# A routed feed-forward, attention, and a second routed feed-forward in one kernel: the expert routing rewritten with other VectorE operations

**Trace summary.** The page is one execution under the profiler, slowest core; times in us unless marked ns, Lnnn a source line. Parts: engine busy times, 40 slices in busy tenths (PEclk is TensorE's granted clock), DMA queues, the critical chain, the costliest instruction groups (busy, mean ns, idle before and its releaser), DMA issues.

```text
span 582.1 us, 9090 instructions
## 1 busy us (share of the span) xinstructions
PE 515.6 (89%) x2794; PEld 374.6 (64%) x2795; DVE 298.0 (51%) x834; ACT 206.4 (35%) x371; POOL 208.3 (36%) x250
## 2 busy tenths in 40 slices
PE   0977799999999998999999999797679999999980
PEld 0655578888888775555555554365557888888870
DVE  3787797223444556546635356547861212344354
ACT  0336533333333435544653454131203232323230
POOL 5300267566666521001000000210124655766630
PEclk9988599999999999999999999988888999999996
DMA  8977345548686311101000000042004454878765
GB/s 256 305 260 258 122 141 170 172 151 265 197 306 191 124 37 36 29 10 37 1 1 0 1 2 0 5 176 104 6 21 143 152 173 146 279 263 292 246 217 216
DMA packets 35760, 80.21 MB, mean 138 GB/s; under 512 B 5916, under 2 KB 5932, under 8 KB 35730
## 3 DMA queue, kind: packets, MB, share of 16 engines
q0 software_dynamic: 12576, 37.36, 20.3%
q1 hardware_dynamic: 18930, 34.09, 17.0%
q10 hardware_dynamic: 4224, 8.39, 4.2%
HBM read 50.45 MB, written 33.03 MB: 143 GB/s over the span
## 4 chain that ended last, share of the span: by engine, by line
PE 78%; DVE 8%; DMA 5%; issue 5%; ACT 2%; POOL 1%; SPq 0%; POOLq 0%; ACTq 0%; DVEq 0%
PE bank L1013 13%; PE bank L1015 13%; PE bank L1014 12%; PE bank L1058 11%; PE bank L901 10%; PE bank L1044 4%; PE bank L1115 4%; PE bank L923 4%; PE bank L1070 2%; PE bank L1038 2%; DMA xres<-in_L_attn_x 2%; DMA fbuf<-xn_rows,row_int 1%; PE bank L907 1%; DMA fbuf<-y_rows 1%; ACT fbuf L495 1%
## 5 line engine op out<-in xcount | busy, mean ns | idle before, releaser
L1013 PE MATMUL bank<-w_hi,rbuf 128*128 x312 | 130.9, 420 | 0.2 <-DVE rbuf L764 0.2
L764 DVE TENSOR_TENSOR rbuf<-bank,rbuf 128x512 fp32r<-128x512 f32 x78 | 53.9, 691 | 145.7 <-ACT rbuf L449 145.7
L1015 PE MATMUL bank<-w_hi,rbuf 128*128 x312 | 123.9, 397 | 0.0
L1014 PE MATMUL bank<-w_lo,rbuf 128*128 x312 | 123.5, 396 | 0.0
L455 ACT COPY fbuf<-bank 128x512 f32<-128x512 f32 x78 | 45.8, 587 | 168.0 <-PE bank L1015 168.0
L901 PE MATMUL bank<-ident,fbuf 128*128 128x128 f32 x504 | 81.8, 290 | 25.0 <-DVE fbuf L549 21.6
L324 POOL DMA_INDIRECT fbuf<-xn_rows,row_int x78 | 77.9, 999 | 66.1 <-ACT fbuf L455 38.4
L330 POOL DMA_INDIRECT y_rows<-fbuf,row_int x78 | 87.7, 1124 | 37.9 <-issue 20.9
L901 PEld LDWEIGHTS bank<-ident,fbuf 128*128 128x128 f32 x504 | 62.9, 147 | 45.3 <-issue 24.3
L803 DVE TENSOR_REDUCE rmax<-bank 128x2 f32<-128x512 f32 x64 | 42.8, 689 | 68.3 <-PE bank L1044 68.2
L1058 PE MATMUL bank<-fbuf,vaug 128*32 128x256 f32 x256 | 66.8, 384 | 4.4 <-ACT fbuf L495 4.4
(11 more groups left out here) (144 smaller groups left out, 516.1 us busy)
## 6 DMA issues: line engine op xcount, KB each, us to landing
fbuf<-y_rows SPq DMA_DIRECT2D x44, 256.0 KB, 3.7
xn_rows<-fbuf SPq DMA_DIRECT2D x32, 256.0 KB, 2.2
w_raw<-in_L_ffn_expert_w ACTq DMA_DIRECT2D x8, 1024.0 KB, 7.2
xres<-in_L_attn_x SPq DMA_DIRECT2D x4, 1024.0 KB, 11.7
out<-xres SPq DMA_DIRECT2D x16, 256.0 KB, 4.2
o_t<-y_rows SPq DMA_DIRECT2D x12, 256.0 KB, 5.5
fbuf<-y_rows SPq DMA_DIRECT2D x4, 512.0 KB, 5.3
fbuf<-xn_rows,row_int POOLq DMA_INDIRECT x78, 3.5
```

The lines of the kernel that those rows point to most:

```text
L764: nc.vector.tensor_tensor(xt_lo[s], bank[s][:], xt_hi[s].bitcast(F32), ALU.subtract).then_inc(F[k]["lo"], 1)
L1013: nc.tensor.matmul(bank[U + s][:], xt_hi[s][:, cols], w_hi[:, w_cols(off, c)], start=(c == 0), stop=False)
L1014: nc.tensor.matmul(bank[U + s][:], xt_hi[s][:, cols], w_lo[:, w_cols(off, c)], start=False, stop=False)
L1015: mm = nc.tensor.matmul(bank[U + s][:], xt_lo[s][:, cols], w_hi[:, w_cols(off, c)], start=False, stop=(c == DC - 1))
```

**Starting point.**

- median of the runs: 584.14 us
- the profiled execution's own time: 583.78 us
- its span in the trace: 582.1 us
- TensorE (PE) busy: 515.6 us, 89%
- VectorE (DVE) busy: 298.0 us, 51%
- ScalarE (ACT) busy: 206.4 us, 35%
- GpSimd (POOL) busy: 208.3 us, 36%
- granted TensorE clock, mean: 0.95 of full
- chain that ended last, by engine: PE 78%, DVE 8%, DMA 5%, issue 5%

**Computes.**

```python
# x: (8, 256, 512) float32, that is 2,048 tokens of 512; 8 experts, two of them for each token
x = x + 0.5 * moe(layernorm(x))      # moe: logits = x @ gate_w; top 2 of 8; softmax of the two;
                                     #      sum of the two experts' products x @ expert_w[e]
x = x + attention(layernorm(x))      # 8 heads of 8, softmax(q @ k) / 8, projected back to 512
x = x + 0.5 * moe(layernorm(x))      # the same gate and the same experts again
```

**Patch.** In `choose`, the searches read the logits in PSUM and no copy is made; the indices are compared as integers without a cast. In `place`, the number of tiles of each expert comes from rounding by a large constant instead of 16 thresholds; the tile and the lane come from rounding as well, not from integer shifts; the product with the token number moves from GpSimd to VectorE, and `inverse` waits only for VectorE. `owners` is no longer called in `place`: all four calls stand in `end`, one ahead of the wait for `inverse`, three after the row numbers. In the first quarter two normalisations stand inside `place`, ahead of its updates. The rows for scattering are worked out after the first tile's `lo`, and ScalarE's exponential stands in the feed-forward's first round.

```diff
-BOTH_AT = QT * E * 2 + PQ + T * E + PQ * E
+BOTH_AT = QT * E + PQ + T * E + PQ * E
+ROUND = 1.5 * 2.0 ** 23
...
-        tile_no = sb("tile_no", [P, NT], F16)
+        tile_no = sb("tile_no", [P, NT + 1], F16)
...
-            const(nc.gpsimd.affine_select(out=before[:], in_=before[:], compare_op=ALU.is_gt, fill=0.0, base=0,
+            const(nc.gpsimd.affine_select(out=before[:], in_=before[:], compare_op=ALU.is_ge, fill=0.0, base=0,
...
-                nc.gpsimd.tensor_copy(tile_8, tile_no[:].unsqueeze(2).broadcast_to([P, NT, PQ])).then_inc(s_lanes, 1)
-                nc.gpsimd.tensor_copy(lane_8, lane[:].unsqueeze(2).broadcast_to([P, P, PQ])).then_inc(s_lanes, 1)
+                nc.gpsimd.tensor_scalar(tile_8, tile_no[:, 0:NT].unsqueeze(2).broadcast_to([P, NT, PQ]), 1.0, None,
+                                        ALU.add).then_inc(s_lanes, 1)
+                nc.gpsimd.tensor_scalar(lane_8, lane[:].unsqueeze(2).broadcast_to([P, P, PQ]), -63.5, None,
+                                        ALU.add).then_inc(s_lanes, 1)
...
-            def route(k, q):
-                S = R[k]
-                tk = token_no[:, q * QT:(q + 1) * QT, :].rearrange("p t j -> p (t j)").unsqueeze(1).broadcast_to([P, NT, PQ])
-                pool.wait_ge(S["same"], q + 1)
-                nc.gpsimd.tensor_tensor(spot[q % 2], spot[q % 2], tk, ALU.mult).then_inc(S["spot"], 1)
...
-                act.wait_ge(R[k]["wexp"], 1)
-                nc.scalar.activation(w_tok[:, 1, :], w_tok[:, 1, :], ACT.Exp).then_inc(R[k]["wexp"], 1)
...
                     for s in range(U):
+                        if first and s == U - 1:
+                            act.wait_ge(R[k]["wexp"], 1)
+                            nc.scalar.activation(w_tok[:, 1, :], w_tok[:, 1, :], ACT.Exp).then_inc(R[k]["wexp"], 1)
                         if not (last and s == U - 1):
...
                 normalised(2, 2, GR)
-                place(0)
-                normalised(3, 0, 2)
+                place(0, lambda: normalised(3, 0, 2))
...
-                        for v in (count[1], tiles[1], last[1], spare, base, ends[1]):
-                            go(nc.vector.memset(v, 0.0))
-                        go(nc.vector.memset(owner, 0.0))
-                    step(nc.vector.tensor_copy(logit, bank[7][:, q * QT * E:(q + 1) * QT * E].rearrange("p (t e) -> p t e", e=E)))
+                        for v, value in ((count[1], 63.5), (tiles[1], 0.0), (last[1], 0.0), (full, 64.5), (base, 63.5),
+                                         (bounds[:, 0, :], 0.0), (more, 0.0), (own, 0.0)):
+                            go(nc.vector.memset(v, value))
                     for b in range(QT):
-                        go(nc.vector.max(top[:, q * QT + b, :], logit[:, b, :]))
+                        t = q * QT + b
+                        go(nc.vector.max(top[:, t, :], bank[7][:, t * E:(t + 1) * E]))
                     done()
                     for b in range(QT):
-                        go(nc.vector.max_index(index[:, b * E:(b + 1) * E], top[:, q * QT + b, :], logit[:, b, :]))
+                        t = q * QT + b
+                        go(nc.vector.max_index(index[:, b * E:(b + 1) * E], top[:, t, :], bank[7][:, t * E:(t + 1) * E]))
                     done()
-                    step(nc.vector.tensor_copy(idx.rearrange("p (t j) -> p t j", j=TOPK),
-                                               index.rearrange("p (t e) -> p t e", e=E)[:, :, 0:TOPK]))
-                    step(nc.vector.tensor_tensor(mask, expert_no[:].unsqueeze(1).broadcast_to([P, PQ, E]),
-                                                 idx.unsqueeze(2).broadcast_to([P, PQ, E]), ALU.is_equal))
+                    chosen = index.rearrange("p (t e) -> p t e", e=E)[:, :, 0:TOPK]
                     pairs = mask.rearrange("p (t j) e -> p t j e", j=TOPK)
+                    step(nc.vector.tensor_tensor(pairs, expert_no[:].unsqueeze(1).unsqueeze(1).broadcast_to([P, QT, TOPK, E]),
+                                                 chosen.unsqueeze(3).broadcast_to([P, QT, TOPK, E]), ALU.is_equal))
                     nc.vector.tensor_tensor(both16[q % 2].rearrange("p (t e) -> p t e", e=E), pairs[:, :, 0], pairs[:, :, 1],
                                             ALU.add).then_inc(S["mask"], 1)
 
-                def place(q):
+                def place(q, between=None):
+
 
                     now, was = q % 2, 1 - q % 2
                     dve.wait_ge(S["pref"], q + 1)
                     pre = bank[6][:, 0:QT * E].rearrange("p (t e) -> p t e", e=E)
-                    go(nc.vector.tensor_tensor(enough, pre, over_t(spare), ALU.is_ge))
+                    begins, ends = bounds[:, q + 1, 0:E], bounds[:, q + 1, 1:E + 1]
                     go(nc.vector.tensor_tensor(rank, pre, over_t(base), ALU.add))
                     step(nc.vector.tensor_tensor(count[now], count[was], bank[6][:, QT * E:QT * E + E], ALU.add))
-                    step(nc.vector.tensor_tensor(above, count[now].unsqueeze(2).broadcast_to([P, E, T]),
-                                                 thresholds[:].unsqueeze(1).broadcast_to([P, E, T]), ALU.is_gt))
-                    step(nc.vector.tensor_reduce(tiles[now], above, AX.X, ALU.add))
-                    step(nc.vector.tensor_tensor(more, tiles[now], tiles[was], ALU.subtract))
-                    step(nc.vector.tensor_tensor_scan(ends[now], one_8[:], more, ends[was][:, E - 1:E], ALU.mult, ALU.add))
-                    step(nc.vector.tensor_tensor(begins, ends[now], more, ALU.subtract))
+                    go(nc.vector.tensor_scalar(rounded, count[now], 1.0 / P, ROUND, ALU.mult, ALU.add))
+                    step(nc.vector.tensor_tensor(enough, rank, over_t(full), ALU.is_ge))
+                    step(nc.vector.tensor_scalar(tiles[now], rounded, ROUND, 1.0, ALU.subtract, ALU.max))
+                    step(nc.vector.tensor_tensor(more[:, 1:E + 1], tiles[now], tiles[was], ALU.subtract))
+                    step(nc.vector.tensor_tensor_scan(bounds[:, q + 1, :], one_9[:], more, bounds[:, q, E:E + 1], ALU.mult, ALU.add))
                     step(nc.vector.tensor_tensor(opened, begins, last[was], ALU.subtract))
                     step(nc.vector.tensor_tensor(slot, enough, over_t(opened), ALU.mult))
                     step(nc.vector.scalar_tensor_tensor(out=slot, in0=slot, scalar=float(P), in1=rank, op0=ALU.mult, op1=ALU.add))
                     step(nc.vector.tensor_tensor(key.rearrange("p (t j) e -> p t j e", j=TOPK),
                                                  mask.rearrange("p (t j) e -> p t j e", j=TOPK),
                                                  slot.unsqueeze(2).broadcast_to([P, QT, TOPK, E]), ALU.mult))
-                    step(nc.vector.tensor_reduce(idx, key, AX.X, ALU.add))
-                    step(nc.vector.tensor_copy(pos, idx))
-                    go(nc.vector.tensor_scalar(tile_lane[:, 0], pos, 7, None, ALU.logical_shift_right))
-                    step(nc.vector.tensor_scalar(tile_lane[:, 1], pos, P - 1, None, ALU.bitwise_and))
-                    step(nc.vector.tensor_copy(tile_lane16, tile_lane))
+                    step(nc.vector.tensor_reduce(where, key, AX.X, ALU.add))
+                    step(nc.vector.tensor_scalar(where_round, where, 1.0 / P, ROUND, ALU.mult, ALU.add))
+                    step(nc.vector.tensor_scalar(tile16, where_round, ROUND, None, ALU.subtract))
 
                     if q == 0:
                         dve.wait_ge(s_lanes, 2 * (k + 1))
                     if q >= 2:
                         dve.wait_ge(S["used"], q - 1)
-                    nc.vector.tensor_tensor(spot[now], tile_8, tile_lane16[:, 0].unsqueeze(1).broadcast_to([P, NT, PQ]),
-                                            ALU.is_equal).then_inc(S["same"], 1)
-                    nc.vector.tensor_tensor(hot[now], lane_8, tile_lane16[:, 1].unsqueeze(1).broadcast_to([P, P, PQ]),
+                    go(nc.vector.scalar_tensor_tensor(out=lane16, in0=tile16, scalar=-float(P), in1=where, op0=ALU.mult, op1=ALU.add))
+                    step(nc.vector.tensor_tensor(spot[now], tile_8, tile16.unsqueeze(1).broadcast_to([P, NT, PQ]), ALU.is_equal))
+                    tk = token_no[:, q * QT:(q + 1) * QT, :].rearrange("p t j -> p (t j)").unsqueeze(1).broadcast_to([P, NT, PQ])
+                    nc.vector.tensor_tensor(spot[now], spot[now], tk, ALU.mult).then_inc(S["same"], 1)
+                    nc.vector.tensor_tensor(hot[now], lane_8, lane16.unsqueeze(1).broadcast_to([P, P, PQ]),
                                             ALU.is_equal).then_inc(S["hot"], 1)
+                    if between:
+                        between()
                     if q < QUARTERS - 1:
-                        owners(q)
-                        step(nc.vector.scalar_tensor_tensor(out=opened, in0=more, scalar=0.0, in1=ends[now],
...
                         step(nc.vector.tensor_tensor(last[now], last[was], opened, ALU.max))
```

(87 more changed lines are left out.)

**Predicted.** It took both gate stages as bound by the chain between VectorE's routing and TensorE's queue. Gains of 7.0 us (second routing) and 6.0 less 1.0 (first) summed to 12.0 us: 572.1 us; predicted 572.3, range 568.5 to 576.5.

**After the run.** The edit saved 2.6% of the run time.

The changed kernel takes 569.0 us, median of four runs (568.1 to 569.97), against 584.14 us (583.12 to 585.94) in the same comparison: a ratio of 0.974, 95% interval 0.971 to 0.977. The forecast was 572.3 us with a range of 568.5 to 576.5. In the traces the span went from 582.1 us to 566.4 us.

The account below looks back on a forecast made before the run.

Parts of the forecast that it names:

- Both gate stages are bound by VectorE's routing and TensorE's queue; what is behind follows.: Both gate stages: shortening `choose` and `place` moves the first expert product; all behind it is TensorE-bound and follows.
- `choose` loses 0.4 us, `place` 0.3 us up to `hot`.: VectorE, per quarter: `choose` loses two dependent steps, 0.4 us; `place` loses a net 0.3 us.
- `owners` is worth 1.31 us a quarter.: VectorE, per quarter: removing `owners` saves 1.31 us, from its first instruction to the next group.
- The first quarter gains 2.4 us ahead of the normalisations, the second 1.9, the third 0.9 behind the fills, the last 0.8.: Second routing: 2.4 us by the first quarter's end, 1.9 in the second, about 0.9 in the third, 0.8 last.
- The clock, 1.5 us in the second routing if it holds, nothing in the first.: Second routing, first quarter: 1.5 us more if the shorter idle keeps TensorE's clock up.
- by the same count 6.0: First routing: a gain of 6.0 us by the second routing's count, before 1.0 us is taken off.
- The second routing gains 7.0 us.: Second routing: the gains of its four quarters and the clock, put at 7.0 us together.
- 1.0 us lost at the start of the first feed-forward.: Moved `owners` and scatter rows eat VectorE's 0.76 us slack before the first low part, delaying the second tile: 1.0 us.
- The prediction's way to a slower kernel: TensorE's queue order sets each quarter; scatter rows and exponential stall each layer's feed-forward some 2 us: 588 us; slower, chance 0.03.

**Why the prediction was right, and where it was too small.**

The main cause of the measured gain is the shorter chain of VectorE steps in the routing, paid out partly as clock: of 16.35 us that the two routings lost, about 4 us are TensorE's clock, which no longer falls behind its wait for the fourth quarter's first tile, and the other 12 us are steps, and waits for GpSimd's product, that left the chain. With TensorE kept busy in that wait by eight matmuls whose output nobody reads, and nothing else changed, the routings lost 4.2 us and the kernel took 579.53 us against 585.89. Neither half of the change carries it: with the moves alone (`owners` and the two normalisations, with the scatter rows and the exponential) the kernel took 574.68 us, with the fewer operations and VectorE's product alone 574.4, both against the same 585.89; with both halves it took 569.0 (against 584.14 in its own comparison). The routings lost 9.6 and 9.8 us from the halves and 16.35 from both; the 3 us that do not add up lie mostly in the first quarter, where each half by itself already ends part of the same wait and of the same low clock.

Point by point, by what the prediction put:

- *Both gate stages are bound by VectorE's routing and TensorE's queue; what is behind follows.* Right. The first expert product moved from 76.92 to 69.61 us, and the whole span by 15.7 us. One reading slipped: the 2.82 us are a wait for the fourth quarter's first tile, which stands in TensorE's queue ahead of the third quarter's last products, and not for the third quarter's tiles.
- *`choose` loses 0.4 us, `place` 0.3 us up to `hot`.* Right: from the start of the searches' part to the last operation of `choose` it was 1.78 us and is 1.39; from the start of `place` to `hot` it was 3.81 and is 3.53.
- *`owners` is worth 1.31 us a quarter.* Right as a sum, wrong as a price of its own. About half a microsecond of it was VectorE waiting for GpSimd's product: its comparison took 0.78 us with the product running and 0.27 us with it gone. With `owners` moved and the product left on GpSimd, the second quarter became only 0.80 us shorter. With the product put back on GpSimd in the changed kernel, VectorE's first update took 0.67 us in place of 0.16 and ended with the product. The Trainium skill's page "SBUF — State Buffer", section "Who interferes with whom", says that a VectorE instruction with two SBUF inputs contends with a GpSimd instruction that reads SBUF, and that the order of issue decides which one waits; the traces agree.
- *The first quarter gains 2.4 us ahead of the normalisations, the second 1.9, the third 0.9 behind the fills, the last 0.8.* Right. Measured, in the first and the second routing: 2.48 and 2.48; 1.83 and 1.99; 1.01 and 1.02; 0.77 and 0.77.
- *The clock, 1.5 us in the second routing if it holds, nothing in the first.* This is the step that failed. It held in both. The second `place` starts 4.90 us sooner after the first one in the first routing and 4.06 us in the second, the normalisations 2.48 us sooner in both, so the clock was worth 2.42 and 1.58 us; the eight unread matmuls alone gave 2.60 and 1.58. The first routing's products ran at 0.54 of full clock behind a wait of 2.18 us, and that stretch was in the trace; the sum of the first routing, "by the same count 6.0", left it out. It is 8.51 us.
- *The second routing gains 7.0 us.* Measured 7.84. The terms that the prediction listed add up to 7.5; it does not say why it counts half a microsecond less.
- *1.0 us lost at the start of the first feed-forward.* Mis-sized: with `owners` in `end`, 0.42 of VectorE's 0.76 us of slack were left ahead of the first low part; the scatter rows made the second low part 0.88 us later, and only 0.34 us of that reached TensorE's second product. By the second gate stage nothing was left of it: from the first expert product to the transposes there it is 300.4 us in both traces.

The forecast gain of 12.0 us was too small by 2.5 us in the first routing and 0.8 in the second, mostly the clock, and by the 1.0 us that were not lost; the rest of the program took back 0.65 us of the routings' 16.35. The routings' misses all point one way, so it is the width of the range, 568.5 to 576.5, and not the sum, that takes in 569.0 us.

The prediction's way to a slower kernel, where the gain runs into fills and a low clock, did not happen; the fills did hold the third quarter, as counted. That place still pays for the clock, in both kernels: the six fills take 2.91 us at a granted clock of 0.50 (1.2 GHz), behind a wait of over 3 us, while ten such fills take 2.56 us at 1.00 after the fourth quarter. By these rows six would take about 1.5 us at full clock, so an estimated 1.4 us per routing is left there; no run tried it.

One to two microseconds either way are, as far as the traces show, not the change at all. Ahead of the second routing both kernels do the same: TensorE waits 1.37 us and then turns three tiles. Before (timeline of TensorE):

```profile
377.36 2.82 PE L901 MATMUL bank<-ident,fbuf 128*128 128x128 f32 x12 [1.37 <-DVE fbuf L549]
380.11 1.88 PE L923 MATMUL bank<-fbuf,gate_sb 128*8 128x128 f32 x8
```

and after:

```profile
370.02 2.82 PE L893 MATMUL bank<-ident,fbuf 128*128 128x128 f32 x12 [1.37 <-DVE fbuf L541]
372.77 1.05 PE L915 MATMUL bank<-fbuf,gate_sb 128*8 128x128 f32 x8
```

The clock fell in one and not in the other, which is most of the 1.54 us by which the stretch between the two routings became shorter. In the first gate stage it was the other way round: there the changed kernel had the low clock (1.87 us for the eight matmuls, before 1.14) and began its routing 1.23 us later. Behind the second routing the changed kernel lost 0.96 us: TensorE used its first gathered rows 5.57 us after the list (the copy of `inverse`'s output in `end`) and not 4.51, and the first expert product stands 8.56 us after the list and not 6.85. GpSimd's first gather came 4.63 us ahead of that use, against 3.57 in the kernel before and 3.48 to 3.64 in the four other kernels traced; why these rows came late is not shown.

**What to carry to other kernels.**

Where two engines hand a chain back and forth, read each wait of TensorE twice: once for its length, and once for the granted clock of the work behind it. A step removed ahead of such a wait can give back the slow stretch too, and a few matmuls in the wait whose output nobody reads show at once what the clock part is worth. Read the matmuls put in as filling the same way, for they too can run at the low clock and hold what stands behind them. Price a removed operation from a stretch where no other engine holds it up, and do not add the gains of two halves that end the same wait.

**What the runs showed of the hardware.**

- Small VectorE operations on 8 to 64 elements that wait for the one before mostly start 0.20 to 0.27 us apart; two that do not wait for each other start 0.08 to 0.10 us apart. In this chain the count of dependent steps matters more than their size.
- Searches of 8 logits took about as long from PSUM as from SBUF: 0.17 us for the index search against 0.16, and 0.32 to 0.40 us for four maximum searches together, once 0.55, against 0.37.
- On GpSimd, filling the two constant tables with an addition took 1.01 and 2.78 us where plain copies took 0.44 and 1.04. It cost nothing at the start: the first normalisation begins at 14.53 us in the changed kernel and at 14.57 before.
